# Attention probabilities transposed by a DMA inside on-chip memory, with the value products two steps later

**Profile.** One profiled execution on the slowest core, in us unless ns is written; L12 is line 12 of the kernel. 1 busy time (PEld: TensorE's weight loads), 2 busy tenths in 40 slices (PEclk: granted clock), 3 DMA queues, 4 the chain that ended last, 5 costly groups with the idle time before them and its releaser, 6 DMA issues.

```text
span 5921.8 us, 80797 instructions; the slowest of 8 cores (5902.8 to 5921.8 us)
## 1 busy us (share of the span) xinstructions
PE 5705.3 (96%) x30592; PEld 2872.7 (49%) x30592; DVE 1449.5 (24%) x3073; ACT 886.6 (15%) x2082; POOL 1305.3 (22%) x708
## 2 busy tenths in 40 slices
PE   3899999999977999999999999999999999999999
PEld 1566666666643444444444444444444444444444
DVE  4366655555552111111111111111111111111111
ACT  1233333333321010000001000000100000010000
POOL 0111111111101222222222222222222222222222
PEclk9999999999988999999999999999999999999999
DMA  9533324122123444665544466554446555444554
GB/s 243 139 128 131 136 83 125 69 67 82 61 75 119 156 153 148 174 211 199 195 157 154 148 188 212 187 192 157 155 148 205 189 197 188 156 156 148 175 201 146
DMA packets 290363, 911.30 MB, mean 154 GB/s; under 512 B 149696, under 2 KB 149696, under 8 KB 202944
## 3 DMA queue, kind: packets, MB, share of 16 engines
q1 hardware_dynamic: 257728, 839.00, 44.2%
q10 hardware_dynamic: 32256, 67.12, 3.0%
HBM read 805.39 MB, written 67.11 MB: 147 GB/s over the span
## 4 chain that ended last, share of the span: by engine, by line
PE 88%; DVE 5%; issue 3%; ACT 2%; DMA 1%; SPq 1%; DVEq 0%; ACTq 0%; POOL 0%; POOLq 0%
PE pu L427 41%; PE pu L442 21%; PE pu L354 10%; PE pu L455 7%; PE pu L366 5%; PE pt L391 2%; ACT arena L628 2%; DVE mx L514 1%; PE pav L406 1%; PE ps L380 1%; DVE nms L518 1%; DVE arena L528 1%; SPq L263 1%; DMA stage<-x 1%; DMA arena<-xn_h 0%
## 5 line engine op out<-in xcount | busy, mean ns | idle before, releaser
L427 PE MATMUL pu<-arena,ring 128*128 128x512 bf16 x11264 | 2434.5, 379 | 0.0
L338 POOL CAST ring<-stage 128x2048 bf16<-128x2048 f32 (+1 forms) x672 | 1245.8, 1854 | 4162.2 <-PE pu L427 1835.4
L427 PEld LDWEIGHTS pu<-arena,ring 128*128 128x128 bf16 x11264 | 1102.8, 98 | 1330.8 <-issue 3.5
L442 PE MATMUL pu<-arena,ring 128*128 128x512 bf16 x5632 | 1236.5, 379 | 0.0
L354 PE MATMUL pu<-arena,ring 128*128 128x512 bf16 x4096 | 931.7, 381 | 115.7 <-DMA arena<-xn_h 115.7
L442 PEld LDWEIGHTS pu<-arena,ring 128*128 128x128 bf16 x5632 | 551.1, 98 | 664.5
L571 DVE SCALAR_TENSOR_TENSOR arena<-pu,us_sb,arena 128x512 bf16<-128x512 f32 x352 | 264.3, 751 | 2164.9 <-PE pu L427 2164.9
L354 PEld LDWEIGHTS pu<-arena,ring 128*128 128x128 bf16 x4096 | 402.0, 98 | 571.7 <-issue 124.0
L672 ACT ACTIVATE arena<-pu,gs_sb 128x512 f32<-128x512 f32 x352 | 241.9, 687 | 2181.8 <-PE pu L427 2181.8
L366 PE MATMUL pu<-arena 128*128 128x256 bf16 x4096 | 489.0, 273 | 0.0
L455 PE MATMUL pu<-arena,ring 128*128 128x512 bf16 x2048 | 462.9, 379 | 0.0
(11 more groups left out here) (24 smaller groups left out, 1212.4 us busy)
## 6 DMA issues: line engine op xcount, KB each, us to landing
stage<-gu SPq DMA_DIRECT2D x352, 1024.0 KB, 4.9
stage<-dw SPq DMA_DIRECT2D x128, 1024.0 KB, 6.4
stage<-wqk SPq DMA_DIRECT2D x64, 1024.0 KB, 7.5
stage<-wo SPq DMA_DIRECT2D x64, 1024.0 KB, 7.5
stage<-dw SPq DMA_DIRECT2D x64, 768.0 KB, 6.0
stage<-x SPq DMA_DIRECT2D x32, 1024.0 KB, 8.9
stage<-wv SPq DMA_DIRECT2D x32, 1024.0 KB, 5.7
arena<-xtr SPq DMA_DIRECT2D x128, 256.0 KB, 7.9
```

The lines of the kernel that those rows point to most:

```text
L338: gp.tensor_copy(ring[:, r % R, 0:cols], stage[:, slot, 0:cols]).then_inc(wcast, 1)
L427: mm = te.matmul(pu[2 * (u % 2) + which][:], wsl[:, 128 * hc:128 * (hc + 1)], bf(XNW[tc] + 512 * hc, 512), start=(hc == 0), stop=(hc == 15))
L442: mm = te.matmul(pu[2 * (u % 2)][:], ring[:, r_dn(w, hb, ic // 16) % R, 128 * (ic % 16):128 * (ic % 16 + 1)], bf(hdn(ic) + 512 * tc, 512), ...
```

**Timings so far.**

| | us |
|---|---|
| three runs | 5908.67, 6247.71, 6484.52 |
| median of the three | 6247.71 |
| the profiled execution: own time | 5923.35 |
| the profiled execution: span of its slowest core | 5921.8 |

**Task.**

```
xn = layernorm(x)                            # 2048 tokens, 2048 features per batch entry
q, k, v = split_heads(xn @ Wq), ...          # 16 heads of 128
scores = einsum('bhsd,bhtd->bhst', q, k) * scaling + mask   # blocks of 64, |bi-bj| <= 2
attn = softmax(scores)
s = einsum('bhst,bhtd->bhsd', attn, v) -> concat heads @ Wo
hdn = silu((xn @ gate.T) * gs) * ((xn @ up.T) * us)
g = silu((hdn @ down.T) * ds)
out = x + s * g
```

**Change tried.** The transposes on TensorE, their PSUM tile and `move_t` are gone. ScalarE issues one transposing DMA per step, from `ATT` to `ATTT` in on-chip memory (128 x 768 bf16, 128 x 512 at the ends). Both have two buffers; the exponential writes into `ATT` and the division is done in place there. The value product of step `a` stands in step `a + 2`. The transposing loads of `xn_h` are issued by ScalarE too, those of the first phase in quarters; the first load of a window pair stands at step 240. The store of the attention output covers two steps where it covered four.

```diff
-            def transposes(a):
-                te.wait_ge(s_nrm, a + 1)
...
-                        mm = te.transpose(pt[:, 384 * sl + 128 * c:384 * sl + 128 * (c + 1)],
-                                          bf(ATT + 384 * sl + 128 * c, 128), ident_sb[:])
...
             def values(a):
-                te.wait_ge(t_ev, a + 1)
+                te.wait_ge(t_in[a % 2], 16 * (a // 2 + 1))
...
-                if a:
-                    values(a - 1)
+                if a >= 2:
+                    values(a - 2)
                 if a < N_QKV - 16:
                     v_group(a + 16)
-                transposes(a)
...
-            def move_t(a):
...
+                if a >= 2:
+                    ac.wait_ge(t_in[a % 2], 16 * (a // 2))
                 for sl in range(2):
-                    i = ac.activation(bf(EXP + 384 * sl, wd), ps[:, sl, 0:wd], AF.Exp, scale=SCALE,
+                    i = ac.activation(bf(ATT[a % 2] + wd * sl, wd), ps[:, sl, 0:wd], AF.Exp, scale=SCALE,
...
+            def transpose_att(a):
+                _, wd, _ = band(a % 16)
+                ac.wait_ge(s_nrm, a + 1)
+                if a >= 2:
+                    ac.wait_ge(av_mm, a - 1)
+                ac.dma_start(out=bf(ATTT[a % 2], 2 * wd).rearrange("p (c t) -> p c t", t=128),
+                             in_=bf(ATT[a % 2], 2 * wd), transpose=True).then_inc(t_in[a % 2], 16)
...
+            def transpose_chunk(cg, quarters=range(4)):
+                for k in range(4):
+                    ac.wait_ge(xn_st[k], 16 * (cg + 1))
...
+                for k in quarters:
+                    ac.dma_start(out=bf(XN[cg % 5] + 2048 * k, 2048).rearrange("p (c t) -> p c t", t=512),
+                                 in_=xn_h[cg][:, 512 * k:512 * (k + 1)], transpose=True).then_inc(xn_in[cg % 5], 16)
+
+            def load_xnw(w):
+                ac.wait_ge(u_b, u_dn(w - 1, 0, 0) if w else N_QKV)
+                for tc in range(2):
+                    ac.dma_start(out=bf(XNW[tc], 8192).rearrange("p (c t) -> p c t", t=512),
+                                 in_=xn_h[2 * w + tc], transpose=True).then_inc(xnw_in[tc], 16)
...
             for t in range(16):
                 ln_rstd(t)
                 ln_store(t)
+                if t in (5, 9, 13):
+                    transpose_chunk(t // 4 - 1)
                 if t >= 8:
                     move_qk(t - 8)
                     move_v(t - 8)
+            transpose_chunk(3)
...
                 exponent(a)
                 if a < N_QKV - 16:
                     move_qk(a + 16)
+                transpose_att(a)
+                if a < N_QKV - 16:
                     move_v(a + 16)
+                if 84 <= a < 88:
+                    transpose_chunk(4, (a - 84,))
+                if a in (112, 113):
+                    transpose_chunk(5, (2 * (a - 112), 2 * (a - 112) + 1))
+                if 114 <= a < 122:
+                    transpose_chunk(6 + (a - 114) // 4, ((a - 114) % 4,))
...
+                if a == N_ATT - 16:
+                    load_xnw(0)
```

More of the change, by code:

```diff
@@ L40 @@
 VW = (24576, 28672)
[L41 to L44, removed]
+ATT = (32768, 33536)
+ATTT = (34304, 35072)
+OST = (35840, 36352)
 LNX = (37120, 39168)
@@ L155, in build @@
         ps = ec(nc.psum_tensor("ps", [128, 2, 512], F32))
-        pt = ec(nc.psum_tensor("pt", [128, 1024], BF16))
         pav = ec(nc.psum_tensor("pav", [128, 512], F32))
@@ L185, in build @@
         s_nrm = semaphore("s_nrm")
-        t_mm = semaphore("t_mm")
-        t_ev = semaphore("t_ev")
+        t_in = [semaphore(f"t_in{i}") for i in range(2)]
         av_mm = semaphore("av_mm")
@@ L255, in load_piece @@
                 sp.dma_start(out=stage[:, slot, 0:cols], in_=src).then_inc(st_in[slot], 16)
[L257 to L271, removed]
             def load_aow(w):
@@ L279, in load_aow @@
                     for i in range(2):
-                        sp.wait_ge(ao_st[i], 16 * 32)
+                        sp.wait_ge(ao_st[i], 16 * 64)
                 for tc in range(2):
@@ L294, in sync_program @@
                 load_piece(n, item)
[L295 to L303, removed]
                 for w in range(NW):
-                    if item == ("r", r_gu(w, 1, 0)) and w == 0:
-                        load_xnw(0)
                     if item == ("r", r_gu(w, 8, 0)):
                         load_aow(w)
-                    if item == ("r", r_dn(w, 3, 3)) and w < NW - 1:
-                        load_xnw(w + 1)
                     for hb in range(16):
@@ L348, in qk_group @@
                 if q % 8 == 0 and i == 0:
-                    te.wait_ge(xn_in[cg % 5], 16 * (cg // 5 + 1))
+                    te.wait_ge(xn_in[cg % 5], 64 * (cg // 5 + 1))
                 if u >= 2:
@@ L382, in scores @@
                 mm.then_inc(s_mm, 1)
-            def transposes(a):
-                _, wd, _ = band(a % 16)
-                te.wait_ge(s_nrm, a + 1)
-                if a:
-                    te.wait_ge(t_ev, a)
-                for sl in range(2):
-                    for c in range(wd // 128):
-                        mm = te.transpose(pt[:, 384 * sl + 128 * c:384 * sl + 128 * (c + 1)],
-                                          bf(ATT + 384 * sl + 128 * c, 128), ident_sb[:])
-                mm.then_inc(t_mm, 1)
             def values(a):
@@ L407, in values @@
                                        bf(VSB[q % 2] + 256 * (t0 // 128 + c) + 128 * sl, 128),
-                                       bf(ATTT + 384 * sl + 128 * c, 128), start=(c == 0), stop=(c == n - 1))
+                                       bf(ATTT[a % 2] + wd * sl + 128 * c, 128), start=(c == 0), stop=(c == n - 1))
                 mm.then_inc(av_mm, 1)
@@ L466, in tensor_program @@
                     qk_group(a + 16)
-                if a:
-                    values(a - 1)
+                if a >= 2:
+                    values(a - 2)
                 if a < N_QKV - 16:
                     v_group(a + 16)
-                transposes(a)
+            values(N_ATT - 2)
             values(N_ATT - 1)
@@ L524, in normalise @@
                 ve.wait_ge(s_inv, a + 1)
-                if a:
-                    ve.wait_ge(t_mm, a)
                 for sl in range(2):
-                    i = ve.tensor_scalar(bf(ATT + 384 * sl, wd), bf(EXP + 384 * sl, wd), inv[:, sl:sl + 1], None,
-                                         op0=ALU.mult)
+                    i = ve.tensor_scalar(bf(ATT[a % 2] + wd * sl, wd), bf(ATT[a % 2] + wd * sl, wd), inv[:, sl:sl + 1],
+                                         None, op0=ALU.mult)
                 i.then_inc(s_nrm, 1)
-            def move_t(a):
[L533 to L538, removed]
             def move_av(a):
-                k = (a // 4) % 2
+                k = (a // 2) % 2
                 ve.wait_ge(av_mm, a + 1)
-                if a % 4 == 0 and a >= 8:
-                    ve.wait_ge(ao_st[k], 16 * (a // 8))
-                ve.tensor_copy(bf(OST[k], 1024).rearrange("p (s t) -> p s t", t=512)[:, :, 128 * (a % 4):128 * (a % 4 + 1)],
+                if a % 2 == 0 and a >= 4:
+                    ve.wait_ge(ao_st[k], 16 * (a // 4))
+                ve.tensor_copy(bf(OST[k], 512).rearrange("p (s t) -> p s t", t=256)[:, :, 128 * (a % 2):128 * (a % 2 + 1)],
                                pav[:, 0:256].rearrange("p (s t) -> p s t", t=128)).then_inc(av_ev, 1)
@@ L554, in vector_program @@
                 normalise(a)
-                if a:
-                    move_av(a - 1)
+                if a >= 2:
+                    move_av(a - 2)
                 if 16 <= a < 80:
@@ L562, in vector_program @@
                         ln_apply(t)
-                move_t(a)
+            move_av(N_ATT - 2)
             move_av(N_ATT - 1)
@@ L602, in ln_store @@
                              in_=bf(LNX[t % 2], 2048)).then_inc(xn_st[t % 4], 16)
+            def transpose_chunk(cg, quarters=range(4)):
+                for k in range(4):
+                    ac.wait_ge(xn_st[k], 16 * (cg + 1))
+                if cg >= 5:
+                    ac.wait_ge(u_b, 128)
+                for k in quarters:
[6 more added lines that the diff above has]
+                                 in_=xn_h[2 * w + tc], transpose=True).then_inc(xnw_in[tc], 16)
             def move_qk(u):
@@ L626, in exponent @@
                     ac.wait_ge(s_nrm, a)
+                if a >= 2:
+                    ac.wait_ge(t_in[a % 2], 16 * (a // 2))
                 for sl in range(2):
-                    i = ac.activation(bf(EXP + 384 * sl, wd), ps[:, sl, 0:wd], AF.Exp, scale=SCALE,
+                    i = ac.activation(bf(ATT[a % 2] + wd * sl, wd), ps[:, sl, 0:wd], AF.Exp, scale=SCALE,
                                       bias=nms[:, sl:sl + 1], accum_out=sums[:, sl:sl + 1])
                 i.then_inc(s_exp, 1)
+            def transpose_att(a):
+                _, wd, _ = band(a % 16)
+                ac.wait_ge(s_nrm, a + 1)
+                if a >= 2:
+                    ac.wait_ge(av_mm, a - 1)
```

(17 more changed lines are left out.)

**Predicted.** The prediction took TensorE to set the pace in the 256 steps; 125 + 15 - 20 - 14 - 5, about 100 us gained, took 5923 to about 5825 us, range 5760 to 6100 us.

**Effect.** The kernel now needs 0.81% more time.

| | before | changed |
|---|---|---|
| all five runs, median (us) | 6066.96 | 5962.15 |
| lowest (us) | 5908.67 | 5950.95 |
| profiled execution: own time / span of its slowest core (us) | 5923.35 / 5921.8 | 5950.95 / 5949.4 |

The ratio is 1.0081, 95% interval 1.0055 to 1.0108: the change made the kernel 0.8% slower.

What follows compares the result with a forecast made beforehand.

Steps and rivals of the forecast that it cites:

- a dear on-chip transpose: 256 steps: some 4 us of issue or a transfer longer than a step, step about 7.2 us, kernel about 6150 us.
- 20 us for the pair of window loads at step 240: Step 240: two 2 MB loads on ScalarE stop the exponentials for about 24 us, of which 20 are counted as loss.
- 1 us for each of 14 steps: Steps issuing quarter loads on ScalarE: quarters of 3 us each cost perhaps 1 us a step, 14 us lost.
- put at 5 us: Start-up: shifts by some 5 us, counted as loss.
- 125 less 14: 240 full steps: 94 us from transposes plus 31 us of division waits gained, less 14 us for quarter loads.
- 0.39 was read off the weight queue: Each full step: transposes hold TensorE's weight queue 0.39 us of 6.20 us; removing them gains 240 x 0.39 = 94 us.
- 31 less 14: 240 full steps: 31 us of transposes' waits for VectorE's division go, less 14 us for steps with quarter loads.
- 15 less 20: Last 16 steps: 15 us gained though the maximum, exponential and division chain stays, less 20 us for loads at step 240.
- its share of a large load's elements: On-chip transpose, each step: 98,304 elements against a load's 1,048,576, so issue about 1.2 us and landing a few us.

**Why the prediction was wrong.**

The prediction said 5825 us, 100 us off the kernel before, and the kernel came out 0.8% slower (1.0081, interval 1.0055 to 1.0108; the profiled execution 5950.95 us beside 5923.35). That this lies inside the stated range of 5760 to 6100 us is luck: the upper part of the range stood for a dear on-chip transpose, and the time got there another way.

**The main cause** is the three later pairs of transposing window loads, which the change moved from SyncE to ScalarE. Their issue held ScalarE's queue for 57, 65 and 30 us, and TensorE stood still for its evictions for 86.9 us in three waits; the stretch of the four windows grew from 4095.8 to 4189.2 us. With these loads back on SyncE and the rest of the change kept, the stretch was 4095.1 us and the kernel took 5872.1 us beside 5911 to 5919 us of the kernel before; with these loads moved alone, in the kernel before, the stretch was 4186.2 us and it took 5998 to 6004 us. Each pair cut into eight quarters and still on ScalarE, they cost nothing (4095.2 us; ratio to the kernel before 0.9917, interval 0.9888 to 0.9946).

**The step that failed** is the one on what ScalarE's issue of the loads costs. The prediction charged 20 us for the pair of window loads at step 240 and 1 us for each of 14 steps with quarters of a load, and it put the three later pairs, in the down projections, at nothing and gave no reason. It had the durations of the loads in hand, 11.8 us at the median for one load issued by SyncE, but took them over as if they stayed the same on ScalarE, and asked of the 256 steps alone whether ScalarE had room. The trace showed 57.4, 64.7 and 30.0 us for the pairs there, and waits of 35.7, 43.0 and 8.2 us: each time 21.7 us less, which is what the groups with free buffers cover. At the 23.1 to 25.3 us that the same pairs took on SyncE this difference would leave waits of 1.4 to 3.6 us, an estimated 7 us in all; so the step missed the place, and then also the longer issue on ScalarE, which is most of the loss. Why the issue was longer there stays open. The rest of the 93.4 us, 6.5, goes with the restart: TensorE's granted clock was 0.50, the lower of its two levels (1.2 GHz), in the last 17 and 24 us of the two long stops and in the first 2 to 5 us behind each of the three, and the first down groups behind them took 11.1, 11.9 and 12.6 us where others take 9.66.

**The start** was put at 5 us, without a reason, and cost 21 (27 at the median of the eight cores). ScalarE, held by the quarters of the first loads, moved the first projections late: 47.9 us in three waits, where the kernel before lost 32.1 us to late loads at the same place (115.7 less the 83.6 of the first). With those loads back on SyncE, still in quarters, and the later window loads back too, the first scores came at 196.9 instead of 226.2 us, and the kernel took 5842.8 us in one run.

**The 240 steps** gained 84.5 us where 125 less 14 were forecast. The size of the plain step was nearly right: from 6.20 to 5.86 us at the median, 0.34 us where 0.39 was read off the weight queue, so some 80 us and not 94. The steps of 6.9 us that waited for the division went, as forecast. But at its median pace the changed kernel would take 240 x 5.86 = 1406 us, and it took 1438; the kernel before took 1523 where its median pace gives 1488. So 35 us of stretched steps became 32, a gain of 3 where 31 less 14 was forecast. Some 18 of the 32 lie in and just behind the steps that issue quarters (14 were charged), the longest of them 14.3 us, where two quarters were issued one after the other; most of the others lie in the first 80 steps, where the kernel before had some 15 us of them too.

**The last 16 steps** gained 2.3 us where 15 less 20 was forecast, a loss of 5. Both terms had about the right size: a plain step fell from 6.07 to 4.60 us, 22 us over the fifteen others, and the pair of loads at step 240 made one of 23.35 us, 18.8 above the plain one.

**The on-chip transpose** came out at its price, but the reckoning behind it is not borne out. Its issue was taken as its share of a large load's elements, 1.2 us, and it took 1.233 us at the median, with 2.8 us to landing. A quarter of a load has 2.7 times its elements and took as little as 1.33 us, and the share of the fastest whole load (8.1 us) would be 0.76 us. TensorE waited 3.4 us for these transposes in all, and 11.5 to 18.5 us in the kernels with the window loads put right. The danger named for the other side, a dear small transpose, did not come; the slowdown came from the large ones.

The sum as measured: +21.0 - 84.5 - 2.3 + 93.4 = +27.6 us.

The pair on ScalarE took 57 us of its queue, and TensorE stood still for 35.7 us of that; two plain loads of 2 MB took 2.56 us to issue, and 14.4 us each, at the median, to landing. The Trainium skill, "DMA: Bandwidth & Descriptors", section "Issuing engines are not separate DMA queues", says that initiating DMAs on several engines at once only saves the time on the sequencer that it takes to initiate them, "which is usually small relative to the DMA itself". For the plain loads the trace agrees, for the transposing ones it doesn't, and the measurement decides. The Trainium skill, "Advanced Engine Details and Errata", section "X-Bar Transpose (TRN2)", calls transposing DMAs as fast as regular ones. Counted from the start of the issue to the landing they are, in the kernel before: 16.2 us against 15.8 us for 2 MB, at the median. In the windows with ScalarE issuing they were not (16.2 to 39.4 us in the kernel before with these loads moved), and in issue they never were: 7.9 us at the least against 1.3.

**What to carry to other kernels.**

In these traces a transposing DMA kept the queue of the engine that issued it for 1.2 us (98,304 elements) up to 50.1 us (1,048,576 elements, where another of that size took 8.1 us), so count it as work of that engine, with a price measured on that engine and at that place, at every place the change moves it to, and hold each piece against the time for which the engine's consumers have buffers. If such a load has to stand on an engine that also evicts, cut it into pieces shorter than the engine's idle time between two evictions (2.5 to 7.5 us in 12 us here); the sum may be as long as before. In all these kernels the transposing DMAs of SyncE and those of ScalarE stayed apart in time; nothing here shows what happens when they overlap. When a change has a main idea and a side move, put the side move through the whole program: here the idea gained 85 us, and moving loads that it didn't need to move in the windows lost 93.

**What the runs showed of the hardware that was not expected.**

The issue of one 2 MB transposing load took 9.2 to 14.6 us on SyncE and 13.9 to 36.8 us on ScalarE in two kernels with the loads in nearly the same place (22.3 us for the first pair against 51 us). In the changed kernel the pair at step 240 took only 19.0 us on ScalarE, and those of the windows 30 to 65 us. The DMA share was 1.00 in the stretch at step 240 and 1.14 to 1.18 in the three of the windows, but it was 1.14 too in the kernel before while SyncE issued the first pair in 25.3 us. The first load of each window pair on ScalarE took 14.7, 14.5 and 11.9 us, the second 42.7, 50.1 and 18.0, and beside the second SyncE issued 5, 5 and 3 other loads; beside the pair at step 240 it issued none. It looks as if the weight loads, which go on while ScalarE issues and stand behind the transposes while SyncE does, lengthen the issue; this was not tried.

The rows for two plain loads of 2 MB in the changed kernel's timeline, and for the landings in the kernel before:

```profile
1830.71 2.56 SPq L263 DMA_DIRECT2D arena<-ao_h  x2
```

```profile
arena<-ao_h SPq DMA_DIRECT2D x8, 2048.0 KB, 15.8
arena<-xn_h SPq DMA_TRANSPOSE x16, 16.2
```

The small transposes kept nearly to one price: 1.206 us at the least, 1.233 at the median and 2.383 at the most over 256 issues, one of 98,304 elements costing about a seventh of the fastest load of 1,048,576 elements (8.1 us), so somewhat more than its share of a tenth. In the rows stand the small ones, the quarters and the whole loads (minimum, median, maximum in ns):

```profile
L604 ACTq DMA_TRANSPOSE arena<-arena x256: 1206/1233/2383, 232.2 to 1757.2; - x128
L558 ACTq DMA_TRANSPOSE arena<-xn_h x32: 1327/2352/18431, 66.2 to 974.1; - x32
L565 ACTq DMA_TRANSPOSE arena<-xn_h x8: 8111/14598/50127, 1669.8 to 4538.2; - x8
```
